# Both directions of the scan before the attentions of the next batch, and routes six tiles ahead

**Profile.** One profiled execution on the slowest core, in us unless ns is written; L12 is line 12 of the kernel. 1 busy time (PEld: TensorE's weight loads), 2 busy tenths in 40 slices (PEclk: granted clock), 3 DMA queues, 4 the chain that ended last, 5 costly groups with the idle time before them and its releaser, 6 DMA issues.

```text
span 4599.6 us, 62454 instructions
## 1 busy us (share of the span) xinstructions
PE 3833.3 (83%) x17165; PEld 2247.8 (49%) x17165; DVE 3050.8 (66%) x10688; ACT 2536.4 (55%) x6593; POOL 2869.1 (62%) x2774
## 2 busy tenths in 40 slices
PE   4698888999889888899789879997899789976656
PEld 3344445455445544554556445554455355544423
DVE  5476575445788678787787678767884872175265
ACT  1354444566556665666466746665667557764421
POOL 1177666465667766766676667767667657677600
PEclk9898898998889998999799979998899889988766
DMA  1021111122222221222122212222222213221100
GB/s 26 13 52 48 45 48 42 46 64 56 53 53 71 64 57 47 71 63 60 43 64 68 61 41 66 70 60 52 54 70 66 54 45 77 67 51 49 52 0 1
DMA packets 286871, 240.45 MB, mean 52 GB/s; under 512 B 237282, under 2 KB 237954, under 8 KB 286531
## 3 DMA queue, kind: packets, MB, share of 16 engines
q0 software_dynamic: 88064, 180.53, 15.3%
q1 hardware_dynamic: 190018, 46.55, 4.5%
q10 hardware_dynamic: 8448, 9.44, 0.7%
HBM read 235.25 MB, written 1.05 MB: 51 GB/s over the span
## 4 chain that ended last, share of the span: by engine, by line
PE 57%; DVE 24%; ACT 8%; DVEq 4%; issue 4%; POOL 2%; ACTq 0%; DMA 0%; POOLq 0%
PE bank L876 8%; PE bank L782 7%; PE bank L866 7%; PE bank L744 4%; PE bank L732 4%; DVE mwork L1836 4%; ACT rows L1161 3%; PE bank L919 3%; PE bank L845 2%; PE bank L1009 2%; DVE mwork L1842 2%; PE bank L868 2%; PE bank L858 2%; PE bank L932 2%; DVE weight L1719 2%
## 5 line engine op out<-in xcount | busy, mean ns | idle before, releaser
L672 POOL DMA_INDIRECT rows<-in_kv_table,ids_now x2752 | 2848.9, 1035 | 1411.1 <-issue 874.2
L1161 ACT ACTIVATE rows<-rows,w_ring 128x128 f32<-128x128 f32 x2752 | 871.1, 399 | 42.9 <-DMA rows<-in_kv_table,ids_now 40.5
L876 PE MATMUL bank<-weight,tab 128*128 128x512 f32 x1344 | 703.0, 605 | 6.9 <-ACT weight L1219 6.8
L866 PE MATMUL bank<-part,pick 128*128 128x512 bf16 x2016 | 562.7, 389 | 49.0 <-ACT weight L1219 46.8
L1219 ACT ACTIVATE weight<-bank 128x512 f32<-128x512 f32 x672 | 400.3, 596 | 310.4 <-PE bank L868 307.7
L782 PEld LDWEIGHTS bank<-rows,idf 128*128 128x128 f32 x3264 | 439.8, 214 | 81.3 <-issue 51.8
L782 PE MATMUL bank<-rows,idf 128*128 128x128 f32 x3264 | 449.1, 299 | 24.3 <-DVE rows L1542 20.6
L1213 ACT ACTIVATE away<-bank,away_from 128x512 bf16<-128x512 f32 x672 | 461.3, 686 | 0.6 <-PE bank L858 0.6
L866 PEld LDWEIGHTS bank<-part,pick 128*128 128x128 bf16 x2016 | 192.3, 104 | 335.1 <-ACT weight L1219 126.8
L1836 DVE TENSOR_TENSOR_SCAN mwork<-mwork 128x512 f32<-128x512 f32 x256 | 313.9, 1226 | 25.5 <-issue 2.7
L876 PEld LDWEIGHTS bank<-weight,tab 128*128 128x128 f32 x1344 | 260.4, 195 | 108.8 <-ACT weight L1219 8.9
(11 more groups left out here) (307 smaller groups left out, 6357.2 us busy)
## 6 DMA issues: line engine op xcount, KB each, us to landing
rows<-in_kv_table,ids_now POOLq DMA_INDIRECT x2752
tab<-in_kv_table SPq DMA_DIRECT2D x672, 64.0 KB
mwork<-in_W_gT ACTq DMA_DIRECT2D x8, 1024.0 KB, 5.4
out<-h ACTq DMA_DIRECT2D x8, 128.0 KB, 2.2
xzg<-in_ids_by_feature SPq DMA_DIRECT2D x1, 512.0 KB, 3.6
eW<-in_L_ffn_W SPq DMA_DIRECT2D x2, 256.0 KB
wqpk<-in_L_ffn_Wq_pk SPq DMA_DIRECT2D x2, 128.0 KB
wq<-in_L_ffn_Wq SPq DMA_DIRECT2D x2, 128.0 KB
```

The lines of the kernel that those rows point to most:

```text
L672: pool.indirect_dma_start(rows[:, slot, k, :], None, A["kv_table"], bass.IndirectOffsetOnAxis(ap=ids_now[:, parity, c:c + 1], axis=0),).th ...
L866: mm(bank[2][:, :], pick[:, CHUNK * c:CHUNK * c + CHUNK], part[:, h, i, :], start=(i == 0), stop=False)
L876: mm(bank[3][:, :], tab[:, g % TABS, c % PER_TAB, :], weight[:, c % 2, :], start=(c == 0), stop=(c == CHUNKS - 1)).then_inc(acc_ps, 1)
L1161: last = ac(rows[:, slot, k, :], rows[:, slot, k, :], ACT.Copy, scale=w_ring[:, t % RING, c:c + 1])
```

**Starting point.**

| | before |
|---|---|
| median of 3 runs | 4602.48 us (4599.84 to 4604.23) |
| the profiled execution | 4601.36 us, span 4599.6 us |
| mean granted TensorE clock | 0.89 |
| TensorE busy | 3833.3 us (83%) |
| VectorE busy | 3050.8 us (66%) |
| ScalarE busy | 2536.4 us (55%) |
| GpSimd busy (gathers) | 2869.1 us (62%) |

**Task.**

```python
# layer 0: each head picks 16 of 4096 rows; k and v are weighted sums of them
final_scores, pk_idx = jax.lax.top_k(score, FINAL_TOPK)
final_scores = jax.nn.softmax(final_scores, axis=-1)
k = jnp.einsum('bnhk,bnhkd->bnhd', kv_scores, keys_table[ind])
v = jnp.einsum('bnhk,bnhkd->bnhd', kv_scores, values_table[ind])
attn = jax.nn.softmax(jnp.where(causal, q @ k, neg), axis=-1)      # per batch and head
# layer 1: two directions of a scan with 16 states, then experts
h = h * exp(dt * A) + (dt * u) * B;  y = einsum(h, C)
out = concatenate([y_f, y_b]) @ W_out.T
out = sum over the two best experts of w_e * (relu(x @ W1[e] + b1[e]) @ W2[e] + b2[e])
```

**Change tried.** The tower runs the two directions of batch b-1 one after the other and the first attention of batch b behind them (before: between them). The dense heads of batch b now have until unit 11 (9 in the last batch), before 8 (6), and 66 steps of them are left for batch b itself (56 in the last), before 60, 52, 48 and 38. At the end of batch b the routes stand at tile 2 of batch b+2 (before: tile 3). What the output product waits for is adapted.

```diff
--- before.py
+++ after.py
@@ -62,13 +62,14 @@
 HEAD_STEPS = CHUNKS + 4
 DENSE_STEPS = DENSE_PREP + DENSE * HEAD_STEPS
 PREP_FIRST, PREP_UNITS = 4, 2
-DENSE_AT = [None] + [8] * (B - 2) + [6]
-DENSE_REST = [None, 60, 52] + [48] * (B - 4) + [38]
+DENSE_AT = [None] + [11] * (B - 2) + [9]
+DENSE_REST = [None] + [66] * (B - 2) + [56]
 ROUTE_LOAD, CHUNK_LOAD = 1.65, 2.7
 
 
 ROUTE_STEPS = 24
 NORM_STEPS = 3
+AHEAD = 2
 ROUTES_PREP = NORM_STEPS + ROUTE_STEPS // 2
 ROUTES_FREE = NORM_STEPS + 4
 WEIGH_AT = [0.0, 0.15, 0.3, 0.45]
@@ -386,17 +387,17 @@
                 yield from gates(b)
                 for d in range(2):
                     yield from direction(b, d, (b + 1) * TPB)
-                yield from mix_out(b)
+                yield from mix_out(b, (b + 1) * TPB)
                 yield from experts(b)
 
             def tower(b):
 
                 yield from attend(b - 1, TPB - 1, (ao_h, b * TPB - 1))
                 yield from gates(b - 1)
-                yield from direction(b - 1, 0, b * TPB)
-                yield from attend(b, 0, (y_in, 2 * b - 1))
-                yield from direction(b - 1, 1, b * TPB + 1)
-                yield from mix_out(b - 1)
+                for d in range(2):
+                    yield from direction(b - 1, d, b * TPB)
+                yield from attend(b, 0, (y_in, 2 * b))
+                yield from mix_out(b - 1, b * TPB + 1)
                 yield from attend(b, 1, (m_done, b))
                 yield from experts(b - 1)
                 load_wg(b)
@@ -475,9 +476,10 @@
 
             def routing(b):
 
-                yield from route(b + 1, TPB - 1)
+                for j in range(AHEAD, TPB):
+                    yield from route(b + 1, j)
                 yield from route_norm(b + 2)
-                for j in range(TPB - 1):
+                for j in range(AHEAD):
                     yield from route(b + 2, j)
 
 
@@ -501,11 +503,11 @@
             n_first = 2 * NORM_STEPS + (2 * TPB - 1) * ROUTE_STEPS
 
 
-            n_routes = (TPB - 1) * ROUTE_STEPS + NORM_STEPS
+            n_routes = AHEAD * ROUTE_STEPS + NORM_STEPS
             at = 20
             batch(0, (first_tower(), paced(weights, UNITS0)),
                   (first_routes, evenly(n_first, at) + [0] * (UNITS0 - at)),
-                  (many(route_norm(2), *(route_tile(t) for t in range(2 * TPB, 3 * TPB - 1))),
+                  (many(route_norm(2), *(route_tile(t) for t in range(2 * TPB, 2 * TPB + AHEAD))),
                    [0] * at + evenly(ROUTES_PREP, PREP_FIRST) + evenly(n_routes - ROUTES_PREP, UNITS0 - at - PREP_FIRST)),
                   (dense(1, 0, DENSE_STEPS - DENSE_REST[1]),
                    [0] * at + evenly(DENSE_PREP, PREP_FIRST)
@@ -514,14 +516,14 @@
 
             turn = lambda i: (ATTEND_STEPS, 22 + 6 * i, 0.3 + 0.05 * i, 0.9 + 0.5 * i)
             halves = lambda more: [(SOFTPLUS_STEPS, 20, 1.8, 0.4), (NST + 2, 29, 2.4 + more, 1.8)]
-            weights = [turn(3), (GATES_STEPS, 28, 1.2, 0.9), *halves(0.5), turn(0), *halves(0.0),
+            weights = [turn(3), (GATES_STEPS, 28, 1.2, 0.9), *halves(0.5), *halves(0.0), turn(0),
                        (OUT_STEPS, 20, 0.2, 1.1), turn(1), (EXPERTS_STEPS, 30, 1.1, 2.2), turn(2)]
             tower_dve, tower_pe = (loads(weights, UNITS, k) for k in (2, 3))
 
             def route_fill(b):
 
                 at, to = DENSE_AT[b], DENSE_AT[b] + PREP_UNITS
-                return (fill(ROUTE_STEPS + ROUTES_FREE, tower_dve[:at], ROUTE_LOAD) + [1] * PREP_UNITS
+                return (fill((TPB - AHEAD) * ROUTE_STEPS + ROUTES_FREE, tower_dve[:at], ROUTE_LOAD) + [1] * PREP_UNITS
                         + fill(n_routes - ROUTES_FREE - PREP_UNITS, tower_dve[to:], ROUTE_LOAD))
 
             def dense_lines(b):
@@ -538,7 +540,8 @@
 
             b = B - 2
             batch(b, (tower(b), paced(weights, UNITS)),
-                  (route(B - 1, TPB - 1), evenly(ROUTE_STEPS, DENSE_AT[b]) + [0] * (UNITS - DENSE_AT[b])),
+                  (many(*(route(B - 1, j) for j in range(AHEAD, TPB))),
+                   fill((TPB - AHEAD) * ROUTE_STEPS, tower_dve[:DENSE_AT[b]], ROUTE_LOAD) + [0] * (UNITS - DENSE_AT[b])),
                   *dense_lines(b))
             store(b - 1)
 
@@ -1031,8 +1034,9 @@
                 add_y(NST - 1)
                 yield from idle(2)
 
-            def mix_out(b):
+            def mix_out(b, tiles):
                 pe.wait_ge(y_in, 2 * b + 2)
+                pe.wait_ge(ao_h, tiles)
                 for j in range(TPB):
                     for d in range(2):
                         last = mm(bank[6][:, D * j:D * j + D], gate[:, 2 * d, P * j:P * j + P], woutT[:, d, :],
```

**Effect.** New time over old: 0.9964, so close to no change.

The changed kernel takes 4586.01 us (4583.17 to 4588.98) against 4602.48 us of the kernel before; the ratio is 0.9964, with a 95% interval of 0.9952 to 0.9976. It is 16.5 us faster. The profiled execution took 4583.17 us, its span is 4581.4 us, 18.2 under that of before.

The account below looks back on a forecast made before the run. Inside a middle batch no engine alone was taken as the limit; TensorE and VectorE would both have to be full in its first part. The sum was 4602 + 60 - 30 = 4632 us, range 4550 to 4700.

Parts of the forecast that it names:

- +10 us for a middle batch: Whole middle batch: first part 252 us, preparation 80, rest about 158, so 480 becomes 490 us; +50 us over batches 1 to 5.
- The feared balance of the first part: First eleven units of a middle batch: VectorE 221 and TensorE 224 us would both have to be full; put at 252 us.
- Two sizes: First part of a middle batch: VectorE gains 102 us to reach 221; TensorE gains 50 us of dense steps and 33 of direction.
- Preparation unchanged at 80 us: Dense preparation of a middle batch: stays at 80 us, with TensorE busy 52.7 us at a clock of 0.64.
- Batches 6 and 7, +10 us: Last two batches: together 10 us longer.
- Early batches, -30 us: Batches 0 to 2: batch 0 gives back about 17 us, batches 1 and 2 13; the route tile leaving batch 0 gives nothing.
- Dense steps into the last batch: 18 dense steps (50 us) leave batches 0, 1 and 2 for the last batch, whose TensorE has room.
- The other side: Whole kernel near 4550 us if the first eleven units' balance costs nothing, 50 us leave a full TensorE and attentions stall less.

**Why the prediction was wrong.**

The forecast was 4632 us, slower, with 4550 to 4700 as its range; measured were 4586.01 us, faster. Its terms against the profiled executions, whose spans differ by 18.2 us:

| us | forecast | measured |
|---|---|---|
| batch 0 | -17 | -18.6 |
| batches 1 and 2 (+10 each, less 13 for dense steps that leave them) | +7 | -6.1 |
| batches 3 to 5 (+10 each) | +30 | +3.4 |
| batches 6 and 7 | +10 | +5.8 |
| after the last batch | 0 | -2.6 |

**What made the kernel faster.** One line, which the prediction never priced: in batch 6 the route steps (searches, nearly all on VectorE) are no longer spread evenly over the units but by the levelling, which keeps them away from the scans. In the kernel before, that line alone brings 4584.94 us (0.9963 of before, interval 0.9952 to 0.9974), as much as the whole change; with the line undone in the changed kernel the time is 4604.55 us (1.0008, 0.9998 to 1.0017), the time of before. Beside the scans VectorE was nearly full: in three units of batch 6 it was busy 75.1 of 83 us and TensorE waited 18.4 us for its products (10.8 of them for that of dt u and B); levelled, the same units took 68 us and these waits were 6.4 (2.7). The Trainium skill, "TensorE: Matmul & The Clock Gate", in the table that opens the page, calls VectorE's queue strict FIFO. By that rule a scan step cannot pass a route step issued ahead of it; the trace agrees, with the matmuls' waits for the scan's products twelve microseconds shorter once the route steps had moved.

**Everything else in the change adds up to nothing.** It moves work between batches at prices that cancel. Six dense steps (matmuls over the whole table) and one route tile leave batch 0, which falls by 18.6 us, about 9 for each: with the dense steps put back batch 0 took 1008.3 us, with the route tile put back 1008.4, against 999.7 with neither and 1018.3 with both. Eight dense steps leave batch 1 (-7.8 us). Against this, the second route tile costs batch 6 17.2 us (487.7 with it, 470.5 without); batches 2 to 5 pay 5.1 together (each less than equal batches differ by), the last 4.4. So batch 6 shows only +1.4, a gain of some 17 us hidden under a cost of as much. To say that the line made the gain is to say it of the balance: the batches that got shorter are 0 and 1, and the line pays what their relief costs later. The routes are better left seven tiles ahead: the changed kernel then takes 4577.49 us (0.9943, 0.9927 to 0.9960).

**The step that failed: +10 us for a middle batch.** The prediction reasoned that the first part of a middle batch (the units ahead of the dense preparation) takes in 83 us of TensorE work and grows by 92, from 160 to 252, since VectorE and TensorE "would have to be full at once", and that the rest loses the same 83 us and shrinks by 82, from 240 to 158. Ten a batch, 50 us over batches 1 to 5. Measured in batch 4, cut at the batch's own units: the first part takes in 66.9 us of TensorE work and grows by 74 (190 to 264), the preparation by 3 (72 to 75), and the last part loses 67.2 us of work and shrinks by 75 (225 to 150). So work put in was priced rightly, at 1.1 us for each us of TensorE's work. Work taken out was not: the prediction gave back one for one and left TensorE's idle time in the rest as it was, 18 us before and 19 after, but 1.1 came back there too, and the idle time fell from 16.3 to 8.6 us. What differs there is that the second direction of the scan leaves that part with the dense steps: VectorE's share of it goes from 81% to 65%. In the kernel before with only the counts of dense steps changed, the direction stays there; 23 us of TensorE work left that part, VectorE kept its 182 us, and the part shrank by 8 only, with TensorE idle for some 31 us in place of 16.3. That kernel took 4644.84 us (1.0085, 1.0068 to 1.0101).

**The feared balance of the first part** was real, and small. TensorE's idle time there rose from 22.7 to 29.8 us; 9 more were forecast. With the routes seven tiles ahead, which takes 24 route steps out of it, the first part fell from 264 to 253 us, at most 7.8 of it TensorE's own work for the tile and the rest idle time; the last part grew by 14, and the batch was no shorter (489.9 against 488.7 us).

**Two sizes were off and hid each other.** VectorE was forecast at 221 us in the first part and measured at 221.17, which is luck: the window of 160 us that the forecast built on began 30 us after the batch did and missed 20 us of VectorE's work, and what came in was 82 us and not 102. TensorE's 83 us were 67, and a dense step at 2.8 us was too dear. It was worked out from mean durations, which overlap (1344 matmuls of 605 ns would make 813 us, and were busy 703.0); that is a part of it, the rest stays open. In the kernel before with only the counts changed, eighteen steps more in the first part raised TensorE's busy time by about 27 us, not 50. The window's late start made no loss by itself, as the forecast's three windows together covered 480 of the 487 us of a batch.

**Preparation unchanged at 80 us:** it is 72 us before and 75 after, so 3 us a batch were missed.

**Batches 6 and 7, +10 us:** measured +1.4 and +4.4, but near only by luck, since the term held neither the levelled line (17 us off batch 6 in the kernel before) nor the 17 us of the second route tile. Without the line the change ends at 4604.55 us: 27 us of the 46 between forecast and measurement would be missed all the same.

**Early batches, -30 us:** measured -18.6 and -7.8, and +1.7 in batch 2, in sum close. Its split was wrong. Batch 0 was to gain 17 us by six dense steps and nothing by the route tile; each gave about 9. Of the 8 us that the tile costs in the last twelve units of batch 0, at least 5.7 are its work on TensorE, and at most 2.3 are idle time, though VectorE has 36.5 us more to do.

**Dense steps into the last batch, "whose TensorE has room":** right, with a smaller price at one end and a larger at the other. With 18 steps moved back into batch 6 the kernel took 4607.49 us; a step costs 1.85 us in batch 6 and 0.79 in the last batch, where 2.8 and about 0 were assumed.

**The other side** was seen at 4550 us, by early batches relieved in full and calmer attentions. The direction held. The relief came by half, 26.4 us in batches 0 and 1 where 50 were meant; the last part of a middle batch, where the attentions stand, did get calmer (idle 8.6 us in place of 16.3), but the first part and the preparation took 12.4 us of idle time more.

**What to carry to other kernels.**

A diff that moves large things can owe its balance to a small line in it; price each line by the stretch it acts in, and try the smallest alone. When work moves between two stretches, price both ends by the same rule: to charge 1.1 us for a us of work where it comes in and give back 1.0 where it goes out makes a loss out of nothing, and how much comes back hung here on the other engine's work: 67 us of TensorE work gave back 75 where VectorE's work left with it, and 23 us gave back 8 where it stayed. Filler work for one engine belongs beside stages that leave that engine idle, and where an engine that others wait for is at 90%, 19 us of filler in 83 us cost 15.

**What the runs showed that was not expected.**

In the changed kernel VectorE is busy 216 us in the first eleven units of batch 6, whether the route steps there are levelled or spread evenly, and these units take 256 us levelled and 276 spread: what counts is the load beside the scans, not the average over the stretch. With the even spread TensorE waited 21.8 us for the product of dt u and B, with the levelled one 8.7.

In the two units of dense preparation the granted clock stood at 0.60 to 0.66 in both kernels, a mean between its levels of 1.2 and 2.4 GHz, while TensorE was busy 47.01 of 72 and 44.72 of 75 us; neither what stands beside the preparation nor the order ahead of it changed that.
